# Values three units behind their scores in a grouped attention, its normalisation inside the layer before, and rows issued ahead of weights

**Profile.** One profiled execution on the slowest core, in us unless ns is written; L12 is line 12 of the kernel. 1 busy time (PEld: TensorE's weight loads), 2 busy tenths in 40 slices (PEclk: granted clock), 3 DMA queues, 4 the chain that ended last, 5 costly groups with the idle time before them and its releaser, 6 DMA issues.

```text
span 2511.3 us, 36601 instructions
## 1 busy us (share of the span) xinstructions
PE 2326.6 (93%) x10980; PEld 1471.2 (59%) x10980; DVE 1700.1 (68%) x3209; ACT 1031.2 (41%) x2701; POOL 1582.0 (63%) x1351
## 2 busy tenths in 40 slices
PE   7998899999978999999999969998999899679998
PEld 3555566666655555566666645555555555346665
DVE  4887577777733332677777733334489998978886
ACT  4665466666631111566666621113322232122322
POOL 4775788787831111788888821114499989947764
PEclk9999999999999999999999989998999999889999
DMA  4100000000010111000000010100000000000000
GB/s 151 38 0 10 12 9 11 8 10 8 9 64 20 29 32 54 12 9 10 9 8 8 9 42 16 38 23 4 0 1 1 0 1 37 1 1 17 17 17 17
DMA packets 53247, 47.98 MB, mean 19 GB/s; under 512 B 5864, under 2 KB 50608, under 8 KB 52400
## 3 DMA queue, kind: packets, MB, share of 16 engines
q1 hardware_dynamic: 53168, 47.03, 5.9%
HBM read 23.64 MB, written 6.55 MB: 12 GB/s over the span
## 4 chain that ended last, share of the span: by engine, by line
PE 30%; issue 29%; POOL 25%; DVE 11%; DMA 3%; POOLq 1%; ACT 1%; SPq 0%; DVEq 0%; ACTq 0%
PE bank L614 10%; PE bank L624 6%; POOL arena L1591 5%; POOL arena L1609 5%; POOL arena L1603 5%; PE bank L686 4%; POOL arena L1697 3%; PE bank L463 3%; DVE arena L1342 2%; PE bank L495 2%; DVE arena L303 2%; DMA arena<-F 1%; POOL arena L315 1%; POOL arena L1700 1%; DMA X<-in_x 1%
## 5 line engine op out<-in xcount | busy, mean ns | idle before, releaser
L544 PE MATMUL bank<-arena 128*128 128x512 f32 x768 | 370.9, 608 | 9.0 <-DVE arena L1175 8.0
L1591 POOL TENSOR_TENSOR arena<-arena 128x512 f32<-128x512 f32 x256 | 266.0, 1040 | 169.6 <-DVE arena L1149 169.6
L614 PE MATMUL bank<-arena 128*128 128x512 f32 (+1 forms) x704 | 316.8, 594 | 1.0 <-DVE F L1187 1.0
L880 ACT ACTIVATE arena<-arena 128x256 f32<-128x256 f32 x512 | 256.0, 501 | 73.7 <-DVE arena L1144 71.5
L943 ACT ACTIVATE arena<-bank,arena 128x512 f32<-128x512 f32 x96 | 65.9, 686 | 422.8 <-PE bank L614 422.8
L1259 DVE SCALAR_TENSOR_TENSOR arena<-bank,arena 128x512 f32<-128x512 f32 x96 | 71.6, 748 | 247.7 <-ACT arena L943 247.7
L315 POOL TENSOR_TENSOR arena<-arena,F 128x2048 f32<-128x2048 f32 x47 | 192.2, 4103 | 44.0 <-ACT F L977 42.8
L614 PEld LDWEIGHTS bank<-arena 128*128 128x128 f32 (+1 forms) x704 | 131.3, 188 | 140.8 <-issue 135.3
L624 PE MATMUL bank<-arena 128*128 128x256 f32 (+1 forms) x768 | 185.2, 386 | 27.5 <-DVE arena L1259 27.5
L1138 DVE TENSOR_TENSOR arena<-bank,arena 128x512 f32<-128x512 f32 x256 | 175.0, 683 | 48.2 <-PE bank L514 47.6
L544 PEld LDWEIGHTS bank<-arena 128*128 128x128 f32 x768 | 139.5, 195 | 115.4 <-issue 109.8
(11 more groups left out here) (178 smaller groups left out, 4986.5 us busy)
## 6 DMA issues: line engine op xcount, KB each, us to landing
X<-in_x SPq DMA_DIRECT2D x8, 512.0 KB, 3.9
arena<-F SPq DMA_DIRECT2D x64, 64.0 KB
arena<-F SPq DMA_DIRECT2D x16, 256.0 KB
out<-X SPq DMA_DIRECT2D x8, 512.0 KB, 2.9
arena<-F SPq DMA_DIRECT2D x64, 63.5 KB
arena<-F SPq DMA_DIRECT2D x16, 254.0 KB
arena<-in_wqkv SPq DMA_DIRECT2D x2, 1536.0 KB, 6.7
arena<-in_w SPq DMA_DIRECT2D x2, 1386.0 KB, 6.7
```

Of the source, the lines that this page charges most:

```text
L544: mm = pe.matmul(dst, s2_hT[:, k], wqkv[:, k, lo:lo + 512], start=k == 0, stop=k == KD - 1)
L614: mm = pe.matmul(bank[b + 2 * (j % 2)][0:n, :], w1[:, k, c:c + n], s3_hT[:, k], start=k == 0, stop=k == KD - 1)
L880: i = act.activation(pr[:, p, h], pr[:, p, h], ACT.Exp, bias=nmx[:, p, h:h + 1], accum_out=sm[:, p, h:h + 1])
L1591: pool.tensor_tensor(pr[:, p], pr[:, p], rsm[:, p].unsqueeze(2).broadcast_to([P, 2, 2 * P]), ALU.mult).then_inc(s2_nm, 1)
```

**Starting point.**

- median of 3 runs: 2520.02 us (2513.65 to 2520.22)
- the profiled execution's own time: 2513.13 us
- its span: 2511.3 us
- TensorE busy: 2326.6 us (93%)
- VectorE busy: 1700.1 us (68%)
- ScalarE busy: 1031.2 us (41%)
- GpSimd busy: 1582.0 us (63%)
- mean granted TensorE clock: 0.972

**Computes.**

```python
# L0_ffn, each of 2 layers, second half:
x = x + o @ wo
h = shift_token(x)                 # second half of the channels comes from the token before
h = layernorm(h) * lg + lb
a, g = split(h @ w1 + b1); x = x + (a * gelu(g)) @ w2 + b2
...
# L1_attn on layernorm(x), H = 16, G = 4, HD = 4
qkvw = x @ w_qkvw                  # (4, 1024, 1024), cut into 4 chunks of q, k, v, w
scores = q @ k.swapaxes(-2, -1) * HD ** -0.5     # 16 x 16 per token and per channel group
attn = softmax(scores)
o = (attn @ v)
x = x + (o * w) @ w_out
...
# L1_ffn follows, with both operands quantised to FP4 in blocks of 16
```

**Patch.** In the feed-forward half of either layer the shifted rows of the second tile are issued ahead of the next weights instead of behind them. In the last layer the residual addition and the normalisation for the grouped attention are done for tile t - 1 inside tile t, and their result goes to F0 in place of a small buffer; only tile 7 is left to the end. TensorE transposes one half of the sequences before group 0 and the other half in part during it. In the grouped attention the value products of a unit follow some three units behind its scores, in the same group; the ring of buffers, the order on every engine and the place of the output projection are new, the operations on a unit are the same. The 36 transposes of the last block's weights go between the sums of group 7. The outer loop over the two layers is written out on VectorE and GpSimd.

```diff
-RING_D = (("q", 0), ("q", 2), ("q", 4), ("q", 6))
-RING_P = (("v", 0), ("q", 1), ("v", 1), ("v", 2), ("q", 3), ("v", 3), ("v", 4), ("v", 5), ("q", 5), ("v", 6), ("v", 7), ("q", 7))
+RING_D = (("q", 2, 0), ("q", 4, 0), ("q", 6, 0), ("q", 0, -1))
+RING_P = (("v", 6, 1), ("q", 3, 0), ("v", 7, 1), ("v", 0, 0), ("v", 1, 0), ("v", 2, 0), ("q", 5, 0), ("v", 3, 0),
+          ("v", 4, 0), ("q", 7, 0), ("v", 5, 0), ("q", 1, -1))
...
                 sp.wait_ge(s2_f, (l + 1) * (B * T))
+                stage3(l, 1)
                 if l + 1 < LAYERS:
                     attention_weights(l + 1)
                 else:
...
-                stage3(l, 1)
                 piece_in(l * (T - 2))
...
             # TensorE
+            def s4(n):
+                sums4(n, 0)
+                project4(n + 1, 0)
+                sums4(n, 1)
+                sums4(n, 2)
+                if n == GROUPS - 1:
+                    turn_w5(0)
+                sums4(n, 3)
+                if n == 0:
+                    turn4(1, 4)
...
+                out4(n - 2)
+                project4(n + 1, 1)
+                project4(n + 1, 2)
+                sums4(n, 4)
...
+                project4(n + 1, 6)
+                project4(n + 1, 7)
+                sums4(n, 6)
...
+                turn_o(n - 1)
+                sums4(n, 7)
...
             # VectorE, s3
+                    if l == LAYERS - 1 and not (isinstance(t, int) and t == 0):
+                        if j == 3:
+                            stats4(t - 1)
+                        if j == 4:
+                            mean4(t - 1)
+                        if j == 5:
+                            norm4(t - 1)
...
             # VectorE, grouped attention
+            def s4(n):
+                sub4(n, 0)
+                keys(n, 2)
+                values4(n - 1, 6)
+                max4(n, 1)
+                sub4(n, 1)
+                total4(n - 1, 3)
+                keys(n, 4)
+                inverse4(n - 1)
+                max4(n, 2)
+                sub4(n, 2)
+                values4(n - 1, 7)
+                values4(n, 0)
+                max4(n, 3)
+                sub4(n, 3)
+                keys(n, 6)
+                values4(n, 1)
+                add4(n - 2, 0)
+                divide4(n - 1)
+                add4(n - 2, 1)
+                max4(n, 4)
+                sub4(n, 4)
+                values4(n, 2)
+                total4(n, 0)
+                total4(n, 1)
+                max4(n, 5)
+                sub4(n, 5)
+                weigh4(n - 1)
+                values4(n, 3)
+                values4(n, 4)
+                keys(n + 1, 0)
+                max4(n, 6)
+                sub4(n, 6)
+                total4(n, 2)
+                values4(n, 5)
+                max4(n, 7)
+                max4(n + 1, 0)
+                sub4(n, 7)
...
             # GpSimd, s3
+                if l == LAYERS - 1 and not (isinstance(t, int) and t == 0):
+                    hold(pool, s3_f, t + (l * T + 1), held)
+                    pool.tensor_tensor(X[:, t - 1], X[:, t - 1], F0[:, t - 1], ALU.add).then_inc(s4_x2, 1)
...
+                if l == LAYERS - 1 and not (isinstance(t, int) and t == 0):
+                    norm4(t - 1)
...
             # GpSimd, grouped attention
+            def s4(n):
+                products(n - 1, 6)
+                keys(n, 3)
+                products(n - 1, 7)
+                products(n, 0)
+                products(n, 1)
+                products(n, 2)
+                keys(n, 5)
+                products(n, 3)
+                products(n, 4)
+                keys(n, 7)
+                products(n, 5)
+                keys(n + 1, 1)
```

More of the change, by code:

```diff
@@ L286, in used4, with product4 @@
             return (s4_s, 8 * n + (u + 1)) if kind == "q" else (s4_o, 8 * n + (u + 1))
+        def product4(n, u):
+            if u in QK_D:
+                return prodD[slot4(RING_D, "q", n, u)], (s4_qD, len(QK_D) * n + (QK_D.index(u) + 1))
+            return prodP[slot4(RING_P, "q", n, u)], (s4_qP, len(QK_P) * n + (QK_P.index(u) + 1))
         def even_q4(n):
[L290 to L317, removed]
+            return bank[2 + n % 2].rearrange("p (u i e) -> p u i e", u=4, i=2)
@@ new lines, in keys4, with pairs4 @@
+        def keys4(n):
+            return QK[n % H4][:, 1].rearrange("p (e j) -> p e j", j=I4)
+        def pairs4(u):
+            return sc4[:, 2 * u:2 * u + 2].rearrange("p i c j -> p (i c j)").rearrange("p (c j i) -> p i c j", j=I4, i=2)
+        pieces5 = [(dst[0:min(P, cols - c), c // P, r:r + min(P, rows - r)], src, (r // P) * cols, c,
+                    min(P, rows - r), min(P, cols - c))
+                   for dst, src, rows, cols in turns5 for r in range(0, rows, P) for c in range(0, cols, P)]
@@ L652, in _, with turn4 @@
                 s3(l, T - 1, True)
-            def turn4(t):
+            def turn4(q, t):
                 pe.wait_ge(s4_h, t + 1)
[L658 to L661, removed]
+                if t >= 2 or q == 1:
+                    pe.wait_ge(s4_hT, 8 * q + t - 1)
+                for half in range(2):
+                    mm = turn(bank[4 * q + t % 2][:, half * D:(half + 1) * D], F0[:, t, 2 * q + half])
                 mm.then_inc(s4_hps, 1)
             def project4(m, v):
-                if at_least(8 * m + v, 2):
+                if not 0 <= m < GROUPS:
+                    return
+                if 8 * m + v >= 2:
                     pe.wait_ge(s4_wq, 8 * m + (v - 1))
-                pos = m % G4
-                q = 0 if isinstance(m, int) and m < G4 else 1
-                cols = slice(256 * pos, 256 * pos + 256) if isinstance(m, int) else bass.ds(pos * 256, 256)
+                pos, q = m % G4, m // G4
                 for h in range(2):
@@ L690, in turn_o @@
             def turn_o(n):
-                hold(pe, s4_ow, n + 1, held)
-                if at_least(n, 1):
-                    hold(pe, s4_x, 2 * n, held)
+                if not 0 <= n < GROUPS:
+                    return
+                pe.wait_ge(s4_ow, n + 1)
+                if n == 0:
+                    pe.wait_ge(s4_hT, 2 * T)
+                else:
+                    pe.wait_ge(s4_x, 2 * n)
                 for a in range(8):
@@ L711, in out4, with turn_w5 @@
                                 mm.then_inc(s4_y, 1)
[L713 to L732, removed]
+            def turn_w5(part):
+                if part == 0:
+                    pe.wait_ge(w5_back, 32)
+                    pe.wait_ge(s4_wq, 8 * GROUPS)
+                for n, (dst, src, at, c, h, w) in enumerate(pieces5):
+                    if n // 6 == part:
+                        if n >= 3:
+                            pe.wait_ge(s5_wT, n - 2)
+                        pe.transpose(banks5[n % 3][0:w, 0:h], src[0:h, at + c:at + c + w], ident[0:h, 0:h]).then_inc(s5_wps, 1)
@@ new lines, in s4 @@
+            def s4(n):
[6 more added lines that the diff above has]
+                sums4(n, 3)
+                if n == 0:
+                    turn4(1, 4)
+                if n == GROUPS - 1:
+                    turn_w5(1)
+                out4(n - 2)
+                project4(n + 1, 1)
+                project4(n + 1, 2)
+                sums4(n, 4)
+                if n == 0:
+                    turn4(1, 5)
+                if n == GROUPS - 1:
+                    turn_w5(2)
+                project4(n + 1, 3)
+                project4(n + 1, 4)
+                project4(n + 1, 5)
+                sums4(n, 5)
+                if n == 0:
+                    turn4(1, 6)
+                if n == GROUPS - 1:
+                    turn_w5(3)
+                project4(n + 1, 6)
+                project4(n + 1, 7)
+                sums4(n, 6)
+                if n == 0:
+                    turn4(1, 7)
+                if n == GROUPS - 1:
+                    turn_w5(4)
+                turn_o(n - 1)
+                sums4(n, 7)
+                if n == GROUPS - 1:
+                    turn_w5(5)
@@ L744, in _ @@
             project4(0, T - 1)
[L745 to L763, removed]
-                                     ident[0:h, 0:h]).then_inc(s5_wps, 1)
-                        n += 1
-            s4(GROUPS + 1, A=False, C=True, W=False)
-            pe.wait_ge(s5_wT, n)
+            for t in range(4):
+                turn4(1, t)
+            for n in range(GROUPS + 2):
+                s4(n)
+            pe.wait_ge(s5_wT, len(pieces5))
             def s5(t, s):
@@ L954, in _, with turn4 @@
                 s3(l, T - 1, True)
-            def turn4(t):
-                act.wait_ge(s4_hps, t + 1)
-                for s in range(B):
-                    i = act.copy(hT4[:, s // 2, :, 2 * t:2 * t + 2, s % 2],
-                                 bank[2 * (t % 2) + s // 2][:, (s % 2) * D:(s % 2 + 1) * D].rearrange(
+            def turn4(q, t):
+                act.wait_ge(s4_hps, 8 * q + t + 1)
+                for half in range(2):
```

(148 more changed lines are left out.)

305 lines of the change are left out of this document (93 added, 212 removed).

**Outcome.** New time over old: 0.9774, so faster.

The changed kernel takes 2460.91 us (2457.69 to 2466.23, four runs) against 2519.73 us, a ratio of 0.9774 with a 95% interval of 0.9751 to 0.9797: 58.8 us less. Its profiled execution took 2462.19 us; the profiled execution of the kernel before was its fastest (2513.13 us, 6.6 us under the median), so the two traces lie only 51.1 us apart.

A forecast was written before the change was run, and what follows sets the result against it. In steady-state groups no engine had much to give: TensorE busy 37.22, VectorE 36.33, GpSimd 38.77 of 40 us. Gains 15 + 15 + 17 + 2 = 49 us off 2520 us gave 2471 us, range 2440 to 2500 us.

The forecast's parts named there:

- the rows: Start of both feed-forward layers: issuing shifted rows before the weights shortens VectorE's waits by 9 and 6 us, 15 us together.
- the grouped attention, with the way to it: From last feed-forward addition to last gating: gains of 15 us before the first key product, 17 us lag, 2 us more.
- the drain: After the last group's last subtraction: values ended 30 us later, now some 13 us remain; gain 17 us.
- the groups themselves: Eight groups of the grouped attention: about 50.5 us each, perhaps 49, against 50.8 us; the sum's last term is 2 us.
- The groups in steady state: Grouped attention: no engine has much to give, operations stay the same; about 50.5 us a group, perhaps 49.
- The normalisation: Last feed-forward addition to first key product: seven of eight tiles hide in the layer; 39 us become some 24, gain 15 us.
- the sharing of the transfer time: Feed-forward layer starts: rows issued 2.7 and 4.3 us earlier, no longer sharing transfer time, give back 9 and 6 us.
- The transposes of the weights: Last layer's weights, formerly transposed in the drain: they fit where group 7 has no projections.
- the slower forecast: Grouped attention: shorter distances leave GpSimd waiting; 58 us a group, 58 us more, about 2527 us; chance of slower 0.04.

**Why the prediction was right, and where its terms were off.**

The forecast was 49 us off, to 2471 us with a range of 2440 to 2500 us; measured were 58.8 us, 2460.9 us. The main cause is the one it named: work that stood alone at the ends of stages now runs beside other work. The three parts, each undone by itself in the changed kernel, cost 23.8 us (the values again a whole group behind their scores, with the orders, GpSimd's wait and the place of the weights' transposes that belong to that), 22.2 us (the normalisation of all eight tiles after the feed-forward layer) and 11.5 us (the shifted rows behind the weights), 57.5 us of 58.8 us. That the sum comes so close is partly chance: 5.8 of the 22.2 us lie in a longer last group and not in the normalisation. The forecast's terms offset each other too: by the traces the rows gave 11.1 us in place of 15 us, and the grouped attention, with the way to it, 43.1 us in place of 34 us.

**The values.** The forecast gave 17 us to the drain, the time in which the values of the last group are finished, and 2 us to the groups themselves. The drain from the last subtraction to the end of the last gating fell from 29.9 to 10.7 us, 19.2 us, and the stretch of eight groups before it by 4.0 us; putting the whole old order of the groups back cost 23.8 us. The mechanism was right and both terms were a little small.

**The groups in steady state.** The forecast held that in steady state no engine has much to give, and expected some 50.5 us a group, perhaps 49. That was half right. VectorE had 28 us of idle time in six groups and has 1.3 us now, but a group became only 1.6 us shorter in the mean (51.1 to 49.5 us). Over the whole stretch from the first key product to the last gating VectorE's idle time fell from 59.5 to 20.6 us, that is by 39 us, and its busy time rose by 15.8 us. The operations are the same but for one: the sums of the exponentials are taken for two units at once (32 instructions, 38.1 us, in place of 64, 40.6 us). Two operations hold the rise. The changed kernel, by line and shape (count, busy us, mean ns, idle before), scaling (L1415) and gating (L1425):

```profile
L1415 DVE TENSOR_TENSOR arena<-arena 128x1024 f32<-128x1024 f32 x8 | 27.4, 3422 | 0.0
...
L1425 DVE TENSOR_TENSOR arena<-arena,F 128x1024 f32<-128x1024 f32 x8 | 16.0, 2004 | 0.0
```

The kernel before, gating (L1434) and scaling (L1428):

```profile
L1434 DVE TENSOR_TENSOR arena<-arena,F 128x1024 f32<-128x1024 f32 x8 | 13.5, 1692 | 0.3
...
L1428 DVE TENSOR_TENSOR arena<-arena 128x1024 f32<-128x1024 f32 x8 | 12.1, 1516 | 0.1
```

Together 43.4 us in place of 25.6 us: so the closer order bought 39 us of VectorE's idle time and gave 16 us of it back as standstill against GpSimd. That these operations stretch beside GpSimd's products was shown by a wait: in the old order, with GpSimd's products running through them, the two took 4.0 and 4.2 us in the mean, and with GpSimd held back at the start of each group 1.22 and 1.23 us in a steady group. The forecast didn't see this cost; it hid in its small term for the groups.

**The normalisation.** The forecast left some 24 us between the last feed-forward addition and the first key product and gained 15 us; the stretch fell from 39.2 to 19.3 us, 19.9 us, and undoing this part alone cost 22.2 us. The term was too small. Of the 19.3 us that remain, 7.6 us are the last tile's additions and normalisation, and 11.7 us VectorE waits for the transposes, projections and copies; the forecast's 24 us were not split, so which part it had too long stays open. In the feed-forward layer the seven hidden tiles cost little: the last addition came at 1720.95 us, and at 1719.15 us with the normalisation taken out again.

Yet this layer holds the rest of VectorE's added busy time, 21.7 us of 37.5 us. The moved operations don't change the sum; what grew are the operations that subtract the mean and scale, those of the feed-forward half by 12.2 us and those for the grouped attention by 9.6 us, as they now start together with an addition of GpSimd. In the changed kernel, VectorE:

```profile
1551.01 3.41 DVE L1236 TENSOR_SCALAR arena<-arena 128x256 f32<-128x256 f32 x4 [1.58 <-POOL arena L1656]
```

GpSimd:

```profile
1550.94 2.35 POOL L1671 TENSOR_TENSOR X<-X,F  x1
```

The same four operations of VectorE in the kernel before, with no GpSimd operation beside them:

```profile
1560.49 1.38 DVE L1211 TENSOR_SCALAR arena<-arena 128x256 f32<-128x256 f32 x4 [1.58 <-POOL arena L1620]
```

TensorE was busy for 160.00 of 160 us there in both kernels (1530 to 1690 us), so these standstills of 2 us don't show in the time.

**The rows.** The forecast was 9 and 6 us; the two waits fell by 7.1 and 4.0 us, and undoing the order alone cost 11.5 us. That the wait would not vanish was right: 9.1 us remain in both layers, as the issue of the rows' third transfer held the queue for 12.0 us although no weights stood ahead of it. The step that was off is the sharing of the transfer time: the forecast had the rows issued 2.7 and 4.3 us earlier and the rest of its 9 and 6 us from transfers that no longer share. From the issue of the first of the three transfers to the end of the wait, the first layer needed 22.2 us behind the weights and 17.8 us ahead of them, but the second layer 17.4 and 17.7 us: there only the time to issue the weights was gained.

**The transposes of the weights.** The forecast let them fit at no cost into the last group, where TensorE has no projections. That is wrong, though it changed nothing. With them behind the groups, the time from the first key product to the last gating was 405.8 us in place of 413.4 us, but VectorE then waited 13.4 us in place of 3.5 us, and the time stayed (2458.6 us, with runs that overlap). They need their place in either position.

**The way to the other side.** GpSimd waiting in each group for the closer exponentials, at 58 us a group, was the slower forecast. It had 6.3 us of idle time in six groups of the changed kernel, and 24.1 us before. (The 2527 us given for it don't follow from the forecast's own terms either: 2520 us less 47 us, for the rows, the normalisation and the drain, and 58 us more are 2531 us.) What could have made the kernel slower was the opposite: VectorE standing still behind a busy GpSimd. The old lag, with the weights' transposes in the last group and without GpSimd's wait at the start of a group, took 57.5 us a group, and that kernel 2536.9 us; the wait alone took 38.3 us off.

**What to carry to other kernels.**

A pipeline over a few large groups pays for its lag once, in the first and the last group: look for the idle time of the limiting engine there before looking for it in the steady state. When an order is packed closer, read the mean duration of each operation before and after and not the busy share alone, as a fuller engine can be one that waits inside its instructions. A wait that looks like lost time can keep two engines out of each other's way: here one wait of GpSimd, some 3 us a group, was worth 38.3 us in the old order. In the new order a wait for the scaling cost 7.8 us, as the gating then met a product: such a wait has to be measured.

**What the runs showed of the hardware that was not expected.**

In these traces a VectorE multiplication with both inputs in SBUF stood still while a GpSimd multiplication ran. In a steady group of the changed kernel, VectorE's scaling:

```profile
1963.29 3.43 DVE L1415 TENSOR_TENSOR arena<-arena 128x1024 f32<-128x1024 f32 x1
```

and GpSimd's products around it:

```profile
1961.95 3.68 POOL L1714 TENSOR_TENSOR F<-F 128x2048 f32<-128x2048 f32 x1
1965.59 5.06 POOL L1728 TENSOR_TENSOR arena<-arena,F 128x2048 f32<-128x2048 f32 x1
```

The product that began first ended at 1965.63 us; the scaling ended 1.1 us later, about as long as it takes alone (1.2 us); the next product, begun at 1965.59 us, was longer by the 1.0 us that it had to wait. One scaling in the changed kernel waited through two products, and its group took 53.3 us in place of 49.2 us. VectorE:

```profile
1909.97 7.60 DVE L1415 TENSOR_TENSOR arena<-arena 128x1024 f32<-128x1024 f32 x1
```

GpSimd:

```profile
1908.77 3.70 POOL L1714 TENSOR_TENSOR F<-F 128x2048 f32<-128x2048 f32 x1
1912.40 4.08 POOL L1728 TENSOR_TENSOR arena<-arena,F 128x2048 f32<-128x2048 f32 x1
```

In the kernel before, the scaling met a pause of GpSimd. VectorE:

```profile
1909.80 1.21 DVE L1428 TENSOR_TENSOR arena<-arena 128x1024 f32<-128x1024 f32 x1
```

GpSimd:

```profile
1905.95 3.67 POOL L303 TENSOR_TENSOR arena<-F 128x2048 f32<-128x2048 f32 x1
1912.54 4.08 POOL L315 TENSOR_TENSOR arena<-arena,F 128x2048 f32<-128x2048 f32 x1 [2.91 <-ACT F L977]
```

Two runs kept GpSimd's products away from the scaling by a wait, one in the old order at the start of a group and one in the new order until the scaling was done, and its median was 1.22 us in both; the old order without that wait had 3.99 us in the mean. VectorE's operations with one input in PSUM beside one in SBUF (the subtractions, 0.69 us; the key products, 2.28 us) and its reductions kept their durations beside a running product. One SBUF tensor was not a safeguard, though: in the last feed-forward layer, four operations on one tensor with a mean and a factor per partition took 3.41 us beside a GpSimd addition, and 1.38 us without it.

The Trainium skill, "SBUF — State Buffer", section "Who interferes with whom", says this: "A DVE instruction with two SBUF inputs contends with a GpSimd instruction that reads SBUF". By the same page's section "SBUF: two separate sides", whichever of the two starts first has the shared pair of ports for its whole instruction, and the other blocks. Most of the traces agree: the scaling waits for the end of a product that started earlier (3.43 us in place of 1.21 us), and a product issued behind the scaling is lengthened (5.06 us in place of 4.08 us). The scaling of 7.60 us doesn't fit that order, as the second product began 2.4 us after it and yet ran ahead of it; why is open.
